# Four small reorderings in a two-layer transformer kernel: last keys kept sooner, logits read sooner, blocks turned back sooner, half of x added before the scatter

### What does this kernel compute?

```python
x = L0_attn_x
x = _layernorm(x + attention_causal_rope(x))        # 16 heads of 8
x = _layernorm(x + one_expert(x))                   # x + expert of the argmax of 8 scores
x = _layernorm(x + attention_window_and_global(x))  # 0.7 * window of 65 keys + 0.3 * 25 global keys
x = _layernorm(x + moe_top2(x))

def moe_top2(x):
    logits = x @ router_w + router_b                # 8 experts
    gating = softmax(logits where among the top 2, else -1e30)
    h = relu(einsum('td,edh->eth', x, w1) + b1)     # 128 -> 512
    y = einsum('eth,ehd->etd', h, w2) + b2          # 512 -> 128
    return einsum('etd,te->td', y, gating)
```

### What does the change do?

In both attentions ScalarE copies the second half of the next batch's keys ahead of the exponential of step 3, unit 2, instead of behind it. In the second attention VectorE reads the router's logits from their bank after the maxima of unit 2 instead of unit 3. In the last stage TensorE turns a block's outputs back at step 0 of the next block instead of step 2, and VectorE weighs them at step 3 of the next block instead of step 1 of the one after it. Behind the weighing VectorE adds half of each token's row, so that the sum of the two slots holds x, and the residual add over the 8 groups is gone; four of the sums of slots are VectorE's instead of two.

```diff
@@ attention_act
             for u in range(L.units):
+                if j == 3 and u == 2 and th.prep:
+                    keep_stack(1, 1)
                 if th.pass2[j]:
                     exp(j, u)
...
-                if j == 3 and u in (0, 2) and th.prep:
-                    keep_stack(1, u // 2)
+                if j == 3 and u == 0 and th.prep:
+                    keep_stack(1, 0)
@@ attention_dve
                 if first_half:
+                    if (j, u) == (2, 2):
+                        logits()
                     if (j, u) == (2, 3):
-                        logits()
                         best_of(T.best[:, :], 1)
@@
-BY_VECTOR = (0, 4)
+BY_VECTOR = (0, 2, 4, 6)
@@ dispatched_pe
     def back(b):
         pe.wait_ge(M.yt_kept, b + 1)
-        wait(pe, M.ys_done, b)
+        wait(pe, M.ys_done, 2 * b)
...
-        if n % HC == 2 and n > HC:
+        if n % HC == 0 and n > 0:
             back(n // HC - 1)
@@ dispatched_dve
     def weigh(b):
         dve.wait_ge(M.back_done, b + 1)
         wait(dve, M.scattered[b % YRING], 64 * (b // YRING))
-        dve.tensor_tensor(Z.ys[b % YRING].rearrange("p (a d) -> p a d", a=G4),
-                          Z.mi[1][:, :].rearrange("p (a d) -> p a d", a=G4), spread(Z.xb[b % XRING][:, :, C_WEIGHT], D),
+        ys = Z.ys[b % YRING].rearrange("p (a d) -> p a d", a=G4)
+        rows = Z.xb[b % XRING]
+        dve.tensor_tensor(ys, Z.mi[1][:, :].rearrange("p (a d) -> p a d", a=G4), spread(rows[:, :, C_WEIGHT], D),
                           ALU.mult).then_inc(M.ys_done, 1)
-
-    def residual(g):
-        y1, y2, total = (y.rearrange("p (a d) -> p a d", a=G4) for y in (Z.y[0][g], Z.y[1][g], Z.out[g]))
-        if g in BY_VECTOR:
-            dve.wait_ge(M.y_in[g][0], M.y_in[g][1] + 32)
-            wait(dve, M.summed, g)
-            dve.tensor_tensor(total, y1, y2, ALU.add).then_inc(M.summed, 1)
+        dve.wait_ge(M.ys_done, 2 * b + 1)
+        dve.scalar_tensor_tensor(ys, rows[:, :, 0:D], 0.5, ys, ALU.mult, ALU.add).then_inc(M.ys_done, 1)
+
+    def add_choices(g):
+        dve.wait_ge(M.y_in[g][0], M.y_in[g][1] + 32)
+        wait(dve, M.summed, g)
+        dve.tensor_tensor(Z.out[g], Z.y[0][g], Z.y[1][g], ALU.add).then_inc(M.summed, 1)
+
+    def statistics(g):
         dve.wait_ge(M.summed, g + 1)
-        dve.tensor_tensor(total, total, x_from[:, G4 * g:G4 * (g + 1), :], ALU.add).then_inc(M.r_done, 1)
...
-        if n % HC == 1 and n > 2 * HC:
-            weigh(n // HC - 2)
-    weigh(BLOCKS - 2)
+        if n % HC == 3 and n > HC:
+            weigh(n // HC - 1)
     weigh(BLOCKS - 1)
     for g in range(GROUPS):
-        residual(g)
+        if g in BY_VECTOR:
+            add_choices(g)
         statistics(g)
@@ dispatched_pool
     def scatter(b):
         r, rows = b % YRING, Z.xb[b % XRING]
-        pool.wait_ge(M.ys_done, b + 1)
+        pool.wait_ge(M.ys_done, 2 * b + 2)
```

More of the change, by code:

```diff
@@ L1599, in dispatched_act, with dispatched_dve @@
         normalise(g)
-def dispatched_dve(dve, M, Z, x_from):
+def dispatched_dve(dve, M, Z):
     def lower_tokens(b):
@@ L1621, in weigh @@
         wait(dve, M.scattered[b % YRING], 64 * (b // YRING))
-        dve.tensor_tensor(Z.ys[b % YRING].rearrange("p (a d) -> p a d", a=G4),
-                          Z.mi[1][:, :].rearrange("p (a d) -> p a d", a=G4), spread(Z.xb[b % XRING][:, :, C_WEIGHT], D),
+        ys = Z.ys[b % YRING].rearrange("p (a d) -> p a d", a=G4)
+        rows = Z.xb[b % XRING]
+        dve.tensor_tensor(ys, Z.mi[1][:, :].rearrange("p (a d) -> p a d", a=G4), spread(rows[:, :, C_WEIGHT], D),
                           ALU.mult).then_inc(M.ys_done, 1)
-    def residual(g):
-        y1, y2, total = (y.rearrange("p (a d) -> p a d", a=G4) for y in (Z.y[0][g], Z.y[1][g], Z.out[g]))
-        if g in BY_VECTOR:
-            dve.wait_ge(M.y_in[g][0], M.y_in[g][1] + 32)
-            wait(dve, M.summed, g)
-            dve.tensor_tensor(total, y1, y2, ALU.add).then_inc(M.summed, 1)
+        dve.wait_ge(M.ys_done, 2 * b + 1)
[5 more added lines that the diff above has]
+    def statistics(g):
         dve.wait_ge(M.summed, g + 1)
-        dve.tensor_tensor(total, total, x_from[:, G4 * g:G4 * (g + 1), :], ALU.add).then_inc(M.r_done, 1)
-    def statistics(g):
-        dve.wait_ge(M.r_done, 2 * g + 1)
         wait(dve, M.aggr, G4 * g)
@@ L1684, in inverse_deviation @@
     def inverse_deviation(g):
-        pool.wait_ge(M.r_done, 2 * g + 2)
+        pool.wait_ge(M.r_done, g + 1)
         pool.tensor_tensor(Z.rstd[g][:, :], Z.ve[g][:, :], Z.mhalf[:, :], ALU.pow).then_inc(M.rstd, 1)
@@ L1969, in _ @@
                 dve.wait_ge(signal, value)
-            dispatched_dve(dve, F1, Z, x_b)
+            dispatched_dve(dve, F1, Z)
         @block.gpsimd
```

### What does the profiler show before the change?

The page is one execution under the profiler, slowest core; times in us unless marked ns, Lnnn a source line. Parts: engine busy times, 40 slices in busy tenths (PEclk is TensorE's granted clock), DMA queues, the critical chain, the costliest instruction groups (busy, mean ns, idle before and its releaser), DMA issues.

```text
span 1134.2 us, 27975 instructions
## 1 busy us (share of the span) xinstructions
PE 960.8 (85%) x7664; PEld 711.1 (63%) x7664; DVE 770.9 (68%) x3598; ACT 579.3 (51%) x1250; POOL 666.2 (59%) x1493
## 2 busy tenths in 40 slices
PE   3899999999959995899999999999999419999930
PEld 2667777777735552777777777777776318888720
DVE  3877778788826785567677767677775327777736
ACT  2566666666622332355555455554545107777724
POOL 3566666566632222267668787787778522565556
PEclk8999999999978998599999999999999559999965
DMA  6111111211032432111112121211211157777636
GB/s 179 37 40 44 29 44 29 48 25 44 22 132 95 179 125 84 44 32 28 47 30 57 37 55 45 63 42 55 58 33 35 45 166 230 238 256 249 207 96 163
DMA packets 71377, 98.36 MB, mean 87 GB/s; under 512 B 13689, under 2 KB 43257, under 8 KB 71105
## 3 DMA queue, kind: packets, MB, share of 16 engines
q1 hardware_dynamic: 61040, 83.31, 25.0%
q0 software_dynamic: 4992, 10.30, 2.6%
q10 hardware_dynamic: 5232, 3.42, 1.2%
HBM read 49.48 MB, written 24.77 MB: 65 GB/s over the span
## 4 chain that ended last, share of the span: by engine, by line
PE 71%; DVE 11%; issue 5%; DMA 4%; POOL 3%; ACT 3%; SPq 2%; ACTq 0%; DVEq 0%; POOLq 0%
PE bank L348 6%; PE bank L172 5%; PE bank L253 4%; PE bank L357 4%; PE bank L378 4%; PE bank L1262 4%; PE bank L412 3%; PE bank L168 3%; PE bank L419 3%; PE bank L1496 3%; PE bank L1497 3%; PE bank L1498 3%; PE bank L352 3%; PE bank L387 3%; PE bank L404 3%
## 5 line engine op out<-in xcount | busy, mean ns | idle before, releaser
L536 ACT ACTIVATE p<-bank 128x480 f32<-128x480 f32 (+1 forms) x448 | 239.8, 539 | 271.8 <-PE bank L378 108.4
L669 DVE CUSTOM_DVE_ANT_0 bank<-bank,band 128x160 f32<-128x160 f32 x512 | 156.8, 347 | 91.8 <-PE bank L348 90.2
L669 DVE CUSTOM_DVE_ANT_0 bank<-bank,causal 128x128 f32<-128x128 f32 (+1 forms) x512 | 169.4, 386 | 65.3 <-PE bank L352 51.8
L898 POOL TENSOR_SCALAR_AFFINE_SELECT p<-p 128x380 f32<-128x380 f32 (+1 forms) x256 | 146.3, 601 | 75.7 <-ACT p L536 74.9
L669 DVE DVE_READ_ACCUMULATOR2_ANT nm<- 128x1 f32 x1024 | 143.9, 141 | 0.1
L1675 POOL DMA_INDIRECT y_rows<-p,rows x92 | 90.1, 979 | 83.6 <-DVE p L1622 61.9
L879 POOL TENSOR_SCALAR_AFFINE_SELECT p<-p 128x256 f32<-128x256 f32 (+1 forms) x192 | 90.7, 484 | 64.2 <-ACT p L536 60.9
L348 PE MATMUL bank<-ks,qs 128*128 128x186 f32 x512 | 117.2, 313 | 1.3 <-DVE nm L677 1.1
L348 PEld LDWEIGHTS bank<-ks,qs 128*128 128x128 f32 x512 | 80.4, 198 | 34.0 <-issue 19.3
L378 PE MATMUL bank<-qs,ks 128*128 128x160 f32 x512 | 101.0, 300 | 0.0
L1617 DVE TENSOR_TENSOR ks<-p,ts 128x512 fp32r<-128x512 f32 x92 | 63.9, 694 | 28.4 <-ACT ts L1570 26.7
(11 more groups left out here) (209 smaller groups left out, 2370.0 us busy)
## 6 DMA issues: line engine op xcount, KB each, us to landing
qs<-parts SPq DMA_DIRECT2D x46, 512.0 KB, 5.2
qs<-qf SPq DMA_DIRECT2D x128, 128.0 KB, 2.4
rows<-xr SPq DMA_DIRECT2D x23, 260.0 KB, 3.2
parts<-ks SPq DMA_DIRECT2D x8, 512.0 KB, 2.7
xs<-x_b SPq DMA_DIRECT2D x16, 256.0 KB, 2.9
p<-in_w SPq DMA_DIRECT2D x12, 256.0 KB, 3.2
xin<-in_x SPq DMA_DIRECT2D x16, 128.0 KB, 2.2
parts<-qf SPq DMA_DIRECT2D x4, 512.0 KB, 2.7
```

What stands on the lines that cost most here:

```text
L536: act.activation(pb[:, :, :].rearrange("p u c -> p (u c)")[:, lo:lo + cols], bank[:, 0:cols], ACT.Exp, scale=SCALE).then_inc(L.exp_done, 1)
L669: return dve.tensor_tensor_reduce(at, at, mask, -1.0, -BIG, ALU.add, ALU.min, nm[:, item:item + 1])
L898: pool.affine_select(out=at, in_=at, compare_op=ALU.is_ge, fill=0.0, base=base, pattern=[[0, 4], [sign, hi - lo]], channel_multiplier=-sig ...
```

### What were the times without the change?

| what | value |
|---|---|
| median of 3 runs | 1143.39 us (1137.0 to 1153.99) |
| profiled execution | 1135.99 us, span 1134.2 us |
| PE busy | 960.8 us, 85% |
| DVE busy | 770.9 us, 68% |
| POOL busy | 666.2 us, 59% |
| ACT busy | 579.3 us, 51% |

### Faster or slower?

Run time went down by 2.7%.

The changed kernel takes 1108.64 us (median; 1107.77 to 1111.69) against 1140.2 us (1136.31 to 1153.99) of the kernel before in the same comparison: the ratio is 0.9726, with a 95% interval of 0.9667 to 0.9786. Without that run the median before is 1137.0 us, and the change wins 28.4 us.

The account below looks back on a forecast made before the run. TensorE was taken to bound the kernel nearly everywhere, its few waits being winnable by reordering. 12 + 6 + 2 + 3.5 - 2 = 21.5 us off 1143.39 us gave 1122 us, range 1111 to 1136 us (8 in 10).

Parts of the forecast that it names:

- Keys copied sooner: First attention: copying the last keys ahead of unit 2's exponential ends most of TensorE's 14.7 us of waits; 12 us won.
- Logits read sooner: Router's bank: reading the logits one unit sooner makes most of 7.1 us of TensorE waits vanish; 6 us won.
- Weighing and scatters: Last stage's end: weighing two steps sooner brings scatters forward, 2.8 us less 0.7 us for added half tokens; 2 us won.
- a fuller VectorE: Last stage's loop: 23 new VectorE operations, 16 us against 43 us free, and turning back closer behind ScalarE's copies; 2 us lost.
- forecast's worst case: Last stage: turning back waits for ScalarE's copy and fuller VectorE delays TensorE 1.3 us in 23 blocks; 30 us, ending at 1152 us.
- Closing sums: VectorE's closing chain: eight adds of x leave, two sums of slots join; 4.2 us on paper, 3.5 us counted.

### Why the forecast of 21.5 us was too small

The main cause of the gain is the two reorderings in the attentions: in the traces the first attention became 10.0 us shorter and the second 9.7 us. The step of the forecast that failed is the price of reading the router's logits sooner. It was put at 6 us, from the length of TensorE's waits alone, and nothing was counted for the lower clock that followed some of these waits.

**Keys copied sooner: right in kind, 2 us too large.** The forecast was 12 us, from 14.7 us in which TensorE waited 15 times for ScalarE's copy of the last keys. With this edit alone the wait fell to 0.3 us and the first attention from 264.2 to 254.2 us; the kernel took 0.994 of its time before, with an interval (0.988 to 1.0) that does not settle the size. No wait of size came in its place. Of the waits, 12.7 us lay in that stretch, and 10.0 us came off its length: TensorE was busy 1.3 us longer in it (250.7 us against 249.4) and idle 1.1 us in gaps too short to be listed as waits. The wait cost no more than its length: from 31 us of the span to the end of the first attention the granted clock of the profile before stood at 1.00.

**Logits read sooner: the step that failed.** The forecast took 6 us from 7.1 us of waits. With this edit alone the kernel took 0.992 of its time before, 9.1 us less. In the changed kernel the second attention is 9.7 us shorter than before. Its six iterations with a router take 153.8 us instead of 164.9, 11.1 us less, and 1.3 us are given back near its end by a new wait of 1.15 us. The clock's part was measured apart: when TensorE was given four matmuls of no use to fill the wait, the logits came no sooner, but the second attention was 3.3 us shorter (3.5 us in the six iterations), and the kernel took 0.9971 of its time before, 3.3 us less. So of the 11.1 us some 3.5 are clock, and the other 7.6 are the waits, which the forecast had put at 6. In the profile before, a wait of 1.2 us was followed by 3.5 us at a granted clock of 0.51, the lower of the two levels (1.2 GHz); in the 22 us just ahead of the wait TensorE had been busy for 21.79 us, at full clock. That happened behind three of six such waits, and an iteration with it took 28.2 us instead of 26.9.

The Trainium skill, page "TensorE: Matmul & The Clock Gate", section "A second HAM failure mode: psum-queue depth-cycling", says that short idle gaps of TensorE between groups of matmuls, where they are frequent, can send the clock to and fro between its levels. The trace agrees on the short gap, 1.2 us for a bank of PSUM and then 0.51; frequent these gaps were not, as the six waits for the logits end 52 to 54 us apart.

The other profiles show the same falls. In each of the three kernels in which TensorE idles for the logits (the one before, the one with the keys' copy alone, the one with the last stage alone) the clock fell behind three of the six waits. In the three in which it idles there for 0.3 us at most (the logits alone, the filled wait, the whole change) it fell at none of these places. So it is shown that an idle TensorE in this wait brings the falls, and it is open why half of the waits do.

**Weighing and scatters: the net of two terms came out, by luck.** The forecast won 2 us by weighing a block's outputs two steps sooner, and lost 2 us to a fuller VectorE. The first was 0.8 us: behind the end of the loop's last product the last scatter starts after 9.4 us instead of 10.2, both in the changed kernel and with the last stage changed alone. Twelve scatters in a row became eight, but the eight start hardly sooner: the weighing of the last block but one stands behind VectorE's split of the last step, so TensorE's end now sets it, and the added half (0.70 us) lies on that chain. The second was nothing that the traces show: 15.9 us of VectorE's new work stand in the loop, which from its first to its last product took 151.5 us instead of 150.8, and 151.4 with the keys' copy alone, where its code is that of before. From the first block turned to the first sum of slots the stage takes 169.6 us after and 170.3 before, while it takes 169.5 to 170.7 in the kernels with that code unchanged. The forecast's worst case, 1.3 us lost in each of 23 blocks, did not occur.

**Closing sums: right in kind, 0.8 us too small.** 3.5 us were counted and 4.2 us worked out on paper; the stretch from the first sum to the end fell from 31.0 to 26.7 us, and to 26.5 us with the last stage alone. GpSimd shares this chain, with sums of 1258 ns, and took nothing of the gain that the paper gave.

Added up by the traces: 10.0 + 9.7 + 0.7 + 4.3 = 24.7 us of the change's own stretches, where the forecast had 21.5; the other stretches differ by +3.0, -0.2 and -2.4 us between these two executions, as they do between executions of the same code. Of the 13.3 us by which the kernel ended under the forecast, this explains 3.2: with its terms at these sizes the forecast would have been 1118.7 us. Another 6.4 us lie in the starting point: the forecast counted from 1143.39 us, the median of three runs, and the median before is 1137.0 us when a fourth run is added and the longest is left out. The last 3.7 us are in no trace. More falls of the clock in the longer executions may be in them: in timed runs of the kernel before, the granted clock over the span was 0.930 in one of 1131.81 us and 0.918 in one of 1144.88 us. That is an inference, as no longer execution was traced.

### What carries over to other kernels?

Price a TensorE wait by two rows: its length, and the granted clock in the few microseconds behind it. Compare iterations of the same work in one trace; where their lengths fall into two groups (26.9 and 28.2 us here), look at the clock before looking for work. A cheap test is to fill the wait with matmuls of no use: what the kernel then gains is the clock's share, and what stays is the wait's. Take the starting time from more than three runs where these spread as here (1137.0 to 1153.99 us): it was 6.4 us too high.

### What was not expected of the hardware?

- A wait of 1.1 to 1.2 us dropped the clock behind three of six occurrences and left it at 1.00 behind the other three. The same held, three of six, in two more profiles with these waits. Those of about 1.0 us in the first attention left it at 1.00 each time from 31 us of the span on. What decides was not tried.
- The issue of one scatter on GpSimd takes 1177 ns on average in the changed kernel and 979 ns before, and the casts on VectorE 523 ns against 463 (21.3 us over 46 before). The order of the two engines' work shifted against each other in the loop; which pair of instructions does it was not isolated. The Trainium skill, page "SBUF — State Buffer", section "Who interferes with whom", says that a cast on VectorE can hold the port pair that it shares with GpSimd, which then has to wait. By that section both engines' longer times could be one lock. The trace does not bear this out for the longest issues: 21 that ran beside VectorE's subtraction of L1620 alone took 1.41 us on average (0.96 us before), and 22 that ran beside it and a cast 1.00 us.
- Near the end of the second attention a wait of about 1.1 us ahead of L348 appears with the logits moved, with no releaser in the profile. It takes back 1.3 us in the changed kernel, and 3.7 us with the logits alone, where a fall of the clock follows it. It is left open.
